# Back weight pieces, normalization roots and the last graph's gates rearranged between VectorE, ScalarE and GpSimd in a four-layer graph network kernel

**Trace summary.** The page is one execution under the profiler, slowest core; times in us unless marked ns, Lnnn a source line. Parts: engine busy times, 40 slices in busy tenths (PEclk is TensorE's granted clock), DMA queues, the critical chain, the costliest instruction groups (busy, mean ns, idle before and its releaser), DMA issues.

```text
span 138.2 us, 2220 instructions; the slowest of 8 cores (135.7 to 138.2 us)
## 1 busy us (share of the span) xinstructions
PE 113.1 (82%) x756; PEld 65.9 (48%) x756; DVE 85.6 (62%) x208; ACT 77.6 (56%) x166; POOL 69.1 (50%) x116
## 2 busy tenths in 40 slices
PE   6978975999979977879745959986999999999330
PEld 2367523564644634435332437873675675454110
DVE  0139984898858779775537561604646175876782
ACT  3349848923626316756547069116988495460822
POOL 7089996000036330644991906873698882302231
PEclk9999997799999999999996899999999999999955
DMA  4899999500000000000000000000000000000022
GB/s 105 163 281 278 308 325 343 193 5 0 5 0 5 0 0 0 0 0 5 0 0 0 0 0 5 0 0 0 0 5 2 0 0 5 0 0 0 0 76 76
DMA packets 4894, 7.55 MB, mean 55 GB/s; under 512 B 370, under 2 KB 2674, under 8 KB 4756
## 3 DMA queue, kind: packets, MB, share of 16 engines
q1 hardware_dynamic: 4884, 7.41, 18.0%
HBM read 6.89 MB, written 0.52 MB: 54 GB/s over the span
## 4 chain that ended last, share of the span: by engine, by line
POOL 31%; PE 29%; DVE 13%; issue 11%; ACT 9%; DMA 3%; SPq 1%; POOLq 1%; DVEq 0%
PE psum L1262 10%; POOL rstd L461 6%; POOL w_lo L370 5%; ACT pair_hi L664 4%; DMA const_sb<-in_consts_dram 3%; POOL pair_lo L370 3%; PE psum L1257 3%; PE psum L1258 3%; DVE shift L964 3%; DVE stats L947 2%; DVE row L992 2%; PE psum L1246 2%; POOL tap_sums L484 2%; PE psum L1248 2%; PE psum L1247 2%
## 5 line engine op out<-in xcount | busy, mean ns | idle before, releaser
L458 POOL TENSOR_SCALAR root<-mean_var 128x4 f32<-128x4 f32 (+1 forms) x10 | 1.9, 193 | 37.3 <-DVE mean_var L957 37.0
L964 DVE SCALAR_TENSOR_TENSOR shift<-mean_var,rstd 128x4 f32<-128x4 f32 (+1 forms) x10 | 4.0, 396 | 13.0 <-POOL rstd L461 13.0
L664 ACT ACTIVATE pair_hi<-row,shift,rstd 128x128 f16<-128x128 f32 x16 | 6.6, 482 | 9.3 <-DVE shift L964 9.3
L1257 PE MATMUL psum<-h_hi,w_hi 128*128 128x256 f16 (+1 forms) x52 | 11.8, 274 | 0.0
L1258 PE MATMUL psum<-h_hi,w_lo 128*128 128x256 f16 (+1 forms) x52 | 11.8, 272 | 0.0
L1252 PE MATMUL psum<-at_hi,pair_hi 128*128 128x512 f16 x24 | 10.0, 417 | 2.1 <-ACT pair_hi L664 1.6
L370 POOL TENSOR_TENSOR a_lo<-a_in,a_hi 128x512 f16<-128x512 f32 x8 | 9.6, 1211 | 3.7 <-ACT a_hi L571 3.7
L370 POOL TENSOR_TENSOR w_lo<-w_raw,w_hi 128x384 f16<-128x384 f32 (+3 forms) x4 | 9.3, 2333 | 2.4 <-ACT w_hi L571 2.4
L1253 PE MATMUL psum<-at_lo,pair_hi 128*128 128x512 f16 x24 | 9.9, 411 | 0.0
L461 POOL TENSOR_TENSOR rstd<-root,minus_half 128x4 f32<-128x4 f32 (+1 forms) x10 | 8.9, 895 | 0.8
L1262 PE MATMUL psum<-at_hi,pair_lo 128*128 128x512 f16 x32 | 9.2, 379 | 0.0
(11 more groups left out here) (248 smaller groups left out, 357.4 us busy)
## 6 DMA issues: line engine op xcount, KB each, us to landing
w_raw<-in_weights_dram SPq DMA_DIRECT2D x1, 1088.0 KB, 15.9
at_in<-in_adjT_dram SPq DMA_DIRECT2D x4, 256.0 KB, 5.3
at_in<-in_adjT_dram SPq DMA_DIRECT2D x2, 512.0 KB, 11.5
a_in<-in_adj_dram SPq DMA_DIRECT2D x2, 512.0 KB, 12.3
w_raw<-in_weights_dram SPq DMA_DIRECT2D x1, 642.0 KB, 14.0
row<-in_x_dram SPq DMA_DIRECT2D x2, 256.0 KB, 6.9
out_dram<-row SPq DMA_DIRECT2D x4, 128.0 KB, 1.8
w_raw<-in_weights_dram SPq DMA_DIRECT2D x1, 448.0 KB, 7.6
```

What stands on the lines that cost most here:

```text
L664: nc.scalar.activation(dst[:, t], src[:, t], ACT.Identity, scale=b.rstd[k][:, t:t + 1], bias=b.shift[k][:, t:t + 1]).then_inc(s[done], 1)
L964: v.scalar_tensor_tensor(out=b.shift[k][:, t], in0=b.mean_var[k][:, t, 0], scalar=-1.0, in1=b.rstd[k][:, t], op0=ALU.mult, op1=ALU.mult).t ...
L1257: nc.tensor.matmul(dst, weights[0], hi, start=start, stop=False)
```

**Starting point.**

| quantity | value |
|---|---|
| time, median of 3 runs | 139.82 us (138.88 to 139.85) |
| profiled execution: time, span of its slowest core | 140.03 us, 138.2 us |
| TensorE busy | 113.1 us, 82% |
| VectorE busy | 85.6 us, 62%, 208 instructions |
| ScalarE busy | 77.6 us, 56%, 166 instructions |
| GpSimd busy | 69.1 us, 50%, 116 instructions |
| chain that ended last, by engine | GpSimd 31%, TensorE 29%, VectorE 13%, issue 11%, ScalarE 9%, DMA 3% |

**Reference program.**

```python
def _layernorm(x, eps=1e-5): ...              # mean and variance over the 128 features

# L0: relational graph layer (NADJ = 7: adj twice, shift by one, their transposes, identity)
HW  = einsum('bnf,rfo->rbno', x, W[:, :F]) + einsum('rd,rdo->ro', W_edges, W[:, F:])
out = max_r einsum('rbnm,rbmo->rbno', A, HW) + b
# L1: two graph convolutions and a skip
h   = bn(x);  o = lrelu(adj @ (h @ w1) + b1);  o = lrelu(adj @ (bn2(o) @ w2) + b2)
out = o + adj @ (h @ w_skip) + b_skip
# L2: GIN
h   = (1 + eps) * x + adj @ x;  out = relu(h @ W1 + b1) @ W2 + b2        # adj: (N, N) per graph
# L3: convolution branch, distance-kernel branch, GRU
h = relu(bn(conv1d(xT, conv1_w, 1 tap)));  h = bn(conv1d(h, conv2_w, 17 taps))
x_conv = relu(h + xT)^T
s = x @ w_se^T + b_se;  A = exp(-|s_n - s_m|^2) * adj
x_nmp = A @ relu(x @ w_msg^T + b_msg)
gi = [x_conv, x_nmp] @ w_ih^T + b_ih;  gh = x @ w_hh^T + b_hh
r = sigmoid(gi_r + gh_r);  z = sigmoid(gi_z + gh_z);  n = tanh(gi_n + r * gh_n)
out = (1 - z) * n + z * x

for L in (L0, L1, L2, L3):                    # x (16, 512, 128), adj (16, 512, 512), float32
    x = _layernorm(x + L(x, adj))
```

**Patch.** It does five things. The back weights are cut into nine pieces instead of three; their low halves, and those of the tap sums (now in two halves), are made by VectorE directly from the unscaled weights with the scale in the instruction, so the scaled copies on ScalarE and the subtractions on GpSimd are gone. Of the four normalizations the first keeps its power on GpSimd, which now makes the shift too; the other three find the root on VectorE from a bit-level seed and polynomial steps, nine small instructions, most of their operands in a few columns of PSUM. The gates of the last graph are made by halves of 256 columns, the second halves in banks of the first graph. Loads are issued in another order. The lists of all engines are in new orders.

```diff
...
+BY_POWER = (0,)
+RSQRT_SEED = 1597463007.0
+
+
+ROOT_A1, ROOT_B1, ROOT_A2, ROOT_B2, ROOT = -0.90348227, 1.7067572, -4.24197631, 5.26529555, 13.31228798
...
-PIECES = [("gin1", "conv1"), ("msg", "hh"), ("conv2", "conv2")]
+LOADS = (("gin1", "conv1"), ("msg", "hh"), ("conv2", "conv2"))
+
+
+TAP = {k: WCOLS["conv2"][0] + k * C for k in (0, 5, 9, 13, 17)}
+PIECES = (("gin1",) + WCOLS["gin1"] + (0,), ("gin2", WCOLS["gin2"][0], WCOLS["conv1"][1], 0),
+          ("msg", WCOLS["msg"][0], WCOLS["se"][1], 1),
+          ("conv2", TAP[0], TAP[5], 2), ("conv2", TAP[5], TAP[9], 2), ("conv2", TAP[9], TAP[13], 2),
+          ("conv2", TAP[13], TAP[17], 2),
+          ("ih", WCOLS["ih_conv"][0], WCOLS["ih_nmp"][1], 1), ("hh",) + WCOLS["hh"] + (1,))
+BY_VECTOR = (0, 1, 2, 3, 4, 5, 6, 7, 8)
+TAP_HALF = TAPS // 2 * C // 2
...
+            b.rstd, b.shift, b.root, b.minus_mean, b.guess, b.power = (
+                [own(f"{n}{k}", [P, T]) for k in range(4)]
+                for n in ("rstd", "shift", "root", "minus_mean", "guess", "power"))
+
+
+            small = [b.bank[k][:, N - 32:] for k in (0, 1, 1, 0)]
+            b.root_psum = [m[:, 0:4 * T] for m in small]
+            b.mean_var = [b.mean_var[k][:] if k in BY_POWER else
+                          m[:, 4 * T:6 * T].rearrange("p (t q) -> p t q", t=T) for k, m in enumerate(small)]
...
-            bank = (graph[0].bank[2], graph[0].bank[3], graph[g].bank[3], graph[g].bank[2])[t]
-            return bank[:, N - P:]
+            bank = (graph[g].bank[1], graph[g].bank[2], graph[0].bank[2], graph[0].bank[3])[t]
+            return bank[:, 0:P]
+
+        RESET, UPDATE, INPUT = range(3)
+
+        def gate_bank(g, gate, half):
+
+            first, last = graph[0].bank, graph[1].bank
+            if g < GRAPHS - 1:
+                return (first[1], first[0], first[2])[gate]
+            return ((last[1], first[2]), (last[0], last[3]), (last[2], first[3]))[gate][half]
...
-                (at_load, 0, 0), (x_load, 0), (edges_load, 0), (edges_load, 1), (consts_load,), (at_load, 0, 1),
-                (at_load, 0, 2), (at_load, 0, 3), (w_rel_load,), (w_gcn_load,), (x_load, 1), (at_load, 1, 0),
-                (rel_b_load,), (a_load, 0), (at_load, 1, 1), (bias_rows_load,), (w_back_load, 0), (a_load, 1),
-                (w_back_load, 1), (w_back_load, 2), (store, 0, 0), (store, 0, 1), (store, 1, 0), (store, 1, 1)])
+                (edges_load, 0), (edges_load, 1), (consts_load,), (x_load, 0), (at_load, 0, 0), (at_load, 0, 1),
+                (at_load, 0, 2), (at_load, 0, 3), (x_load, 1), (w_rel_load,), (w_gcn_load,), (a_load, 0),
+                (a_load, 1), (at_load, 1, 0), (at_load, 1, 1), (bias_rows_load,), (rel_b_load,), (w_back_load, 2),
+                (w_back_load, 0), (w_back_load, 1), (store, 0, 0), (store, 0, 1), (store, 1, 0), (store, 1, 1)])
...
-            def norm_root(g, k, some=range(T)):
-
-                b, t = graph[g], slice(some[0], some[-1] + 1)
-                pool.wait_ge(s[VAR_DONE[k]], norms_before(g, k, some) + 1)
+            def norm_power(g, k, half=None):
+
+                b, t = graph[g], norm_tiles(half)
+                pool.wait_ge(s[VAR_DONE[k]], norms_before(g, k, half) + 1)
                 pool.wait_ge(s["memsets_done"], MEMSETS)
                 step(p.tensor_scalar(b.root[k][:, t], b.mean_var[k][:, t, 1], LN_EPS * NORM_SCALE[k] ** 2,
                                      1.0 / NORM_GAIN[k] ** 2, ALU.add, ALU.mult))
+                step(p.tensor_scalar(b.minus_mean[k][:, t], b.mean_var[k][:, t, 0], -1.0, None, ALU.mult))
+                pool.wait_ge(pool_step, steps[0] - 1)
+                step(p.tensor_tensor(b.rstd[k][:, t], b.root[k][:, t], minus_half[:, t], ALU.pow))
                 stepped()
-                p.tensor_tensor(b.rstd[k][:, t], b.root[k][:, t], minus_half[:, t], ALU.pow)\
-                    .then_inc(s[ROOT_DONE[k]], 1)
-
-            def root_last(g, half):
-                norm_root(g, 3, range(HT * half, HT * (half + 1)))
+                p.tensor_tensor(b.shift[k][:, t], b.minus_mean[k][:, t], b.rstd[k][:, t], ALU.mult)\
+                    .then_inc(s[NORM_DONE[k]], 1)
...
             def weights_lo(piece):
-                a, b = WCOLS[PIECES[piece][0]][0], WCOLS[PIECES[piece][1]][1]
-                pool.wait_ge(s["w_back_scaled"], piece + 1)
+                a, b = PIECES[piece][1:3]
+                pool.wait_ge(s["w_back_scaled"], done_before(piece, False) + 1)
                 lo_part(w_lo[:, a:b], w_raw[:, a:b], w_hi[:, a:b]).then_inc(s["w_back_lo_done"], 1)
 
-            def sums_of_taps():
+            def sums_of_taps(half):
 
                 a, b = WCOLS["conv2"]
-                taps = w_raw[:, a + C:b].rearrange("p (j e c) -> p j e c", e=2, c=C)
-                pool.wait_ge(s["w_back_scaled"], len(PIECES))
-                nc.gpsimd.tensor_tensor(tap_sums[:].rearrange("p (j c) -> p j c", c=C), taps[:, :, 1], taps[:, :, 0],
+                taps = w_raw[:, a + C:b].rearrange("p (j e c) -> p j e c", e=2, c=C)[:, 4 * half:4 * half + 4]
+                pool.wait_ge(w_back_loaded[2], 16)
+                nc.gpsimd.tensor_tensor(tap_sums[:, half * TAP_HALF:(half + 1) * TAP_HALF]
+                                        .rearrange("p (j c) -> p j c", c=C), taps[:, :, 1], taps[:, :, 0],
                                         ALU.add).then_inc(s["tap_sums_done"], 1)
-
-            def tap_sums_lo():
-                pool.wait_ge(s["tap_hi_done"], 1)
-                lo_part(w_lo[:, NRAW:], tap_sums[:], w_hi[:, NRAW:]).then_inc(s["w_back_lo_done"], 1)
...
-                (constants,), (idents,), (vectors,), (x_scaled_last,), (gcn_fold,), (x_lo_last,), (gin_diagonal,),
-                (x_and_bias, 0), (norm_root, 0, 0), (w_gcn_lo,), (weights_lo, 0), (x_and_bias, 1), (norm_root, 1, 0),
-                (norm_root, 0, 1), (weights_lo, 1), (sums_of_taps,), (weights_lo, 2), (hidden_lo_first, 0),
-                (norm_root, 1, 1), (tap_sums_lo,), (norm_root, 0, 2), (hidden_lo_first, 1), (features, 0),
-                (h1_lo, 0), (h1_sum, 0), (h1_sum_lo, 0), (norm_root, 1, 2), (x3T_and_shift, 0), (features, 1),
-                (kernel_lo, 0, 0), (h1_lo, 1), (h1_sum, 1), (kernel_lo, 0, 1), (kernel_lo, 0, 2), (kernel_lo, 0, 3),
-                (x3T_and_shift, 1), (kernel_lo, 1, 0), (h1_sum_lo, 1), (kernel_lo, 1, 1), (kernel_lo, 1, 2),
-                (kernel_lo, 1, 3), (root_last, 0, 0), (root_last, 0, 1), (root_last, 1, 0), (root_last, 1, 1)])
+                (constants,), (idents,), (vectors,), (x_scaled_last,), (x_lo_last,), (gcn_fold,), (x_and_bias, 0),
+                (x_and_bias, 1), (sums_of_taps, 0), (w_gcn_lo,), (norm_power, 0, 0), (gin_diagonal,),
+                (norm_power, 1, 0), (sums_of_taps, 1), (hidden_lo_first, 0), (hidden_lo_first, 1), (features, 0),
+                (h1_lo, 0), (h1_sum, 0), (x3T_and_shift, 0), (h1_sum_lo, 0), (features, 1), (h1_lo, 1), (h1_sum, 1),
+                (kernel_lo, 0, 0), (kernel_lo, 0, 1), (h1_sum_lo, 1), (kernel_lo, 0, 2), (x3T_and_shift, 1),
+                (kernel_lo, 0, 3), (kernel_lo, 1, 0), (kernel_lo, 1, 1), (kernel_lo, 1, 2), (kernel_lo, 1, 3)])
...
             def w_back_hi(piece):
-                a, b = WCOLS[PIECES[piece][0]][0], WCOLS[PIECES[piece][1]][1]
-                act.wait_ge(w_back_loaded[piece], 16)
+                a, b, load = PIECES[piece][1:]
+                act.wait_ge(w_back_loaded[load], 16)
                 hi_from(w_hi[:, a:b], w_raw[:, a:b], SW).then_inc(s["w_back_hi_done"], 1)
 
             def w_back_scaled(piece):
 
-                a, b = WCOLS[PIECES[piece][0]][0], WCOLS[PIECES[piece][1]][1]
+                a, b = PIECES[piece][1:3]
                 act.wait_ge(s["w_back_hi_done"], piece + 1)
                 hi_from(w_raw[:, a:b], w_raw[:, a:b], SW).then_inc(s["w_back_scaled"], 1)
 
-            def tap_sums_hi():
-                act.wait_ge(s["tap_sums_done"], 1)
-                hi_from(w_hi[:, NRAW:], tap_sums[:], 1.0).then_inc(s["tap_hi_done"], 1)
...
-            def gru_update(g):
-                act.wait_ge(s["update_psum"], g + 1)
-                nc.scalar.activation(graph[g].gates[:, 1], graph[g].bank[0], ACT.Tanh, scale=0.5 / (SX * SW),
-                                     bias=gate_bias[:, 1:2]).then_inc(s["update_done"], 1)
+            def gru_update(g, half=None):
+                cols = slice(0, N) if half is None else half_of(half)
+                act.wait_ge(s["update_psum"], gates_before(g, half) + 1)
+                nc.scalar.activation(graph[g].gates[:, 1, cols], gate_bank(g, UPDATE, half)[:, cols], ACT.Tanh,
+                                     scale=0.5 / (SX * SW), bias=gate_bias[:, 1:2]).then_inc(s["update_done"], 1)
...
+                (gru_update, 0), (gru_cand, 0, 0), (gru_cand, 0, 1), (gru_hidden, 1), (nmp_hi, 1), (gru_reset, 1, 0),
+                (gru_reset, 1, 1), (gru_update, 1, 0), (gru_cand, 1, 0), (gru_update, 1, 1), (gru_cand, 1, 1),
```

(170 more changed lines are left out.)

236 lines of the change are left out of this document (115 added, 121 removed).

**Outcome.** Faster: a run takes 5.6% less time than it did.

| | before | changed |
|---|---|---|
| time, median | 139.83 us (138.88 to 140.35) | 132.01 us (131.25 to 132.36) |
| profiled execution, span of its slowest core | 138.2 us | 130.1 us |
| mean granted clock of that core | 0.953 | 0.973 |

The ratio is 0.944, with a 95% interval of 0.9375 to 0.9506: 7.8 us less. The prediction was 135.1 us.

A forecast was written before the change was run, and what follows sets the result against it. TensorE was taken as busiest but starved between 60 and 80 us by work behind GpSimd's queue. 139.8 less 3.4 for the chain's pieces and 1.3 for the tail gave 135.1 us, range 131.5 to 138.8.

The forecast's parts named there:

- the tail's gain: Behind the last matmul: update gate by halves, one step and its tanh halve (0.5 us), two steps move ahead (0.8 us): 1.3 us.
- The term for the middle: Chain through tap sums, their low part and the shift: worth 6.8 us, half counted, 3.4 us won.
- Starved for GpSimd between 60 and 80 us: TensorE is busy 13.85 of these 20 us, 6.15 us idle; what it waits for stands behind GpSimd's queue.
- Three pieces on the chain: Tap sums 2.35 us, their low part 2.12, the shift 2.51 - 0.16: 6.8 us, of which half is counted, 3.4 us.
- The halving: Of the three pieces' 6.8 us only 3.4 count; added VectorE work and the features' chain on GpSimd take back the rest.
- the features' chain on GpSimd stays: The features' chain stays on GpSimd and, with the added VectorE work, takes back half of the 6.8 us.
- The stretched shift: Tiny VectorE shift on the chain took 2.51 us during a long GpSimd weight subtraction; counted as 2.51 - 0.16 us.
- The new load order: Loads issued in another order: counted as nothing.
- The rival, VectorE's list as the limit: Some 12 us of new VectorE work, a third before needed low parts, gives 142 us; slower by over 1%: 0.06.

**Why the prediction was right, and which term was too small.**

The kernel went from 139.83 to 132.01 us; 135.1 was forecast, with a range of 131.5 to 138.8. The direction, the place and the size of the tail's gain were right. The term for the middle, the stretch between layer 1 of graph 0 and graph 0's last transposes, was 3.4 us, about half of the 6.6 us won there. The result lies 0.5 us inside the range's lower end, and that is luck, as nothing in the forecast priced the missing part.

- **The main cause.** GpSimd's long work left the middle of the kernel, and it cost there in two ways. VectorE and TensorE waited for results at the back of GpSimd's list, the roots of the normalizations among them; and while GpSimd ran a long subtraction or sum, some of VectorE's instructions stood still whether they needed its result or not (those with two inputs in SBUF, and the scalings). With the weights' low parts and their scaled copies put back on GpSimd and ScalarE the changed kernel took 136.4 us, with the roots of the second and third normalizations put back on GpSimd 134.6 us, with both 142.3 us. The second way is shown by itself by one unused GpSimd subtraction of 3.81 us, which held VectorE for 3.24 us and cost 4.9 us of kernel time, TensorE's clock having fallen to 1.2 GHz behind the wait. ScalarE had a part too: before, GpSimd sat idle for 3.95 us in front of the tap sums until ScalarE's 2.01 us scaled copy was done, and those copies are gone. What that alone is worth was not measured.
- **Starved for GpSimd between 60 and 80 us:** right. TensorE idled for 6.15 of those 20 us and idles for 3.4 now; GpSimd's share of the chain that ended last fell from 31% to nothing.
- **Three pieces on the chain (the tap sums, their low part and a stretched shift) worth 6.8 us, of which half was counted, 3.4 us:** the step that missed. By TensorE's own milestones 6.6 us were won between the start of graph 0's layer 1 and graph 0's last transposes. That 6.8 is close to 6.6 confirms nothing: the three pieces leave out the roots' place in GpSimd's list, which the run with the roots put back prices at 2.6 us. The halving had two grounds. One was that VectorE's added work would take gain back. In the new order it does not: VectorE makes its low parts in pieces of 132 to 768 columns, and between 40 us and the end of the middle none of them stands in the chain that ended last. The ground holds for another order: in the kernel before, with the low parts alone moved to VectorE in whole pieces, 0.81 and 1.49 us of them stood before the critical shift, the middle was only 0.9 us shorter, and the kernel took 140.4 us, no less than before.
- **The other ground, "the features' chain on GpSimd stays":** it stays, but it no longer holds up a root. The prediction priced a root as equally long on either engine, which the runs confirm (1.78 us on an idle GpSimd, 1.63 us in nine steps on VectorE; it had estimated 1.4 for these), and said that it would then stand behind nothing, but gave that no microseconds. The third normalization of graph 1 had its variance at 89.54 us in the kernel before, and its root began at 92.14, behind h1's low part, sum and sum's low part. From variance to scaling it took 4.2 us; in the changed kernel 3.0, although one step is held there for 0.9 us. Putting back the roots cost 2.6 us.
- **The stretched shift,** a 0.16 us instruction that took 2.50 us and was counted as one piece of the chain, was the sign of something general. The Trainium skill, page "SBUF — State Buffer", section "Who interferes with whom", has a rule: VectorE's second read interface is shared with GpSimd, so that a VectorE instruction with two SBUF inputs contends with a GpSimd instruction that reads SBUF, and one in a mode that uses both ports contends with GpSimd too; whichever issued first holds it, and the other blocks fully. For GpSimd's long subtractions and sums this case's traces agree with that rule: the step with both inputs in SBUF took 3.41 instead of 0.17 us and ended 0.03 us after GpSimd; two steps with an input in PSUM passed unharmed during the same 3.81 us; a scaling, which has one SBUF tensor, was held too (four of them 4.85 instead of 1.12 us). They do not agree for every GpSimd instruction that reads SBUF: while GpSimd added a constant to 512 columns for 1.57 us in the changed kernel, a VectorE low part with two SBUF inputs took 0.69 us, as it does with GpSimd idle. Read as a sign of the rule, the shift would have told that a long GpSimd subtraction taken out of the middle is worth more than its place in the queue.
- **Holding against queueing.** In the kernel before, the shift's 2.34 us are the only hold of more than 0.1 us between layer 1 of graph 0 and the third normalization. The rest of the 6.6 us is queueing, ScalarE's copies and the new order, and how it divides stays open. In the new order the hold weighs more: with the weights' low parts put back, VectorE's instructions were longer by 4.4 us together, and no piece of GpSimd's stood in the chain between 40 and 90 us.
- **The tail, 1.3 us:** right in size. From graph 0's last transposes to the end the kernel took 14.3 us before and 12.8 after. It is not the last roots: with the last normalization's roots back on GpSimd the time was 132.05 us. The halves and the order were not separated.
- **The new load order, counted as nothing:** in keeping with the milestones; layer 1 of graph 0 starts at 40.97 us instead of 41.04 on the slowest core, and at 39.2 instead of 39.4 on the median core. The loads were not put back alone.
- **The rival, VectorE's list as the limit, 142 us:** it did not come. VectorE is busy for 97.6 instead of 85.6 us, 12 us more net, but some 13 us of waiting for GpSimd in front of its shifts went away. Nor did the 142 us follow from the rival's own numbers: a third of its 12 us of new work is 4 us, less than the 4.7 us forecast as won. The changed kernel with both shares of work put back took 142.3 us for another reason: the work was on GpSimd, not on VectorE.

**What to carry to other kernels.**

A tiny VectorE instruction that takes microseconds beside a long GpSimd one is not a slow instruction: look up what GpSimd runs until the moment it ends, and price every long GpSimd subtraction or sum by what VectorE does meanwhile, not only by who waits for its result. Two parts that load the same list or hold up the same engine need not add up (2.6 and 4.4 us alone, 10.3 together), so undo them singly and together before giving each a price. Work moved to an engine that waits for others was free here in small pieces between its critical steps (none in the chain), and not in whole pieces ahead of them (0.81 and 1.49 us in front of a critical shift).

**What the runs showed of the hardware.**

- A held VectorE instruction shows as busy time, not as idle time: the mean of the first root step with both inputs in SBUF is 346 ns for 128x4 in the changed kernel against 160 ns for 128x2, since one of five was held for 0.9 us, beside a 1.16 us GpSimd subtraction:

```profile
L1031 DVE SCALAR_TENSOR_TENSOR psum<-power 128x4 f32<-128x4 f32 x5 | 1.7, 346 | 0.1
L1031 DVE SCALAR_TENSOR_TENSOR psum<-power 128x2 f32<-128x2 f32 x2 | 0.3, 160 | 0.0
```

- Not every VectorE instruction is held. In the kernel before, the statistics, which have one input and all tensors in SBUF, took their usual 0.87 us for four during a GpSimd subtraction of 4.32 us. Nor does every GpSimd instruction hold: beside GpSimd's addition of a constant in the changed kernel, from 85.35 to 86.92 us, a VectorE subtraction with two inputs in SBUF was not stretched.

```profile
66.40 4.32 POOL L370 TENSOR_TENSOR w_lo<-w_raw,w_hi 128x2176 f16<-128x2176 f32 x1
```

```profile
69.23 0.87 DVE L947 BATCH_NORM_STATS2 stats<-row 128x6 f32<-128x128 f32 x4
```

```profile
85.35 1.57 POOL L573 TENSOR_SCALAR row<-row,conv_shift 128x512 f32<-128x512 f32 x1
```

```profile
86.38 0.69 DVE L908 SCALAR_TENSOR_TENSOR w_lo<-tap_sums,w_hi 128x512 f16<-128x512 f32 x1
```

- Nine dependent VectorE steps on 128x4 numbers follow each other every 0.2 us, 1.63 us in all, nearly as long as GpSimd's power with its three helpers, 1.78 us.
- With the unused GpSimd subtraction, TensorE waited for 3.17 us, and the same four products behind the wait took 1.89 us in place of 1.04: the granted clock was 0.50 (1.2 GHz) for 4.4 us. The changed kernel has a stretch of that kind from about 68 to 72 us, so the net price, an estimate from the mean clocks of 60 to 80 us (0.83 and 0.91), is 1.6 us.
